# Products with values in two halves, the third score of the next group between them, and two projections side by side

### What does this kernel compute?

```python
q = (x @ wq.T).reshape(b, l, NH, HD)            # NH = 32, HD = 128
k_sel = k_cache[block_idx].reshape(-1, NKV, HD) # 16 blocks of 32 rows
v_sel = v_cache[block_idx].reshape(-1, NKV, HD)
k_full = jnp.concatenate([k_sel, k[0]], axis=0) # 512 + 64 keys
v_full = jnp.concatenate([v_sel, v[0]], axis=0)
...
scores = jnp.einsum('bhld,bhtd->bhlt', qh, k_full) / math.sqrt(HD)
attn = jax.nn.softmax(scores, axis=-1)
out = jnp.einsum('bhlt,bhtd->bhld', attn, v_full)
return out.transpose(0, 2, 1, 3).reshape(b, l, NH * HD) @ wo.T
```

### What was edited?

TensorE's order alone changes, and one semaphore is split. The products with the values of group k are made in two halves of nine key blocks; score 3 of group k + 1 moves from ahead of them to between the halves; projections 2 and 3 stand side by side, with score 2 behind them. The second load of values is waited for at key block 4. No matmul is added or taken away, and the orders of VectorE, ScalarE and GpSimd stay.

```diff
-        in_kt, in_va, in_vb, out_kv, out_x, out_r, in_r = (
-            sig(n, 16) for n in ("in_kt", "in_va", "in_vb", "out_kv", "out_x", "out_r", "in_r"))
+        in_kt, in_va, in_vb, out_kv, out_v, out_x, out_r, in_r = (
+            sig(n, 16) for n in ("in_kt", "in_va", "in_vb", "out_kv", "out_v", "out_x", "out_r", "in_r"))
...
-                        sp.dma_start(dst[g][:, a:16:4, :], src[32 * a:32 * a + 32, :, :]).then_inc(out_kv(("v", g)), 16)
+                        sp.dma_start(dst[g][:, a:16:4, :], src[32 * a:32 * a + 32, :, :]).then_inc(out_v(("v", g)), 16)
...
+                gate.wait_ge(out_v, ("v", g))
                 gate.wait_ge(out_kv, g)
...
-            def values(k):
+            def values(k, half):
 
                 n = sequence(k)
-                gate.wait_ge(p_low, 8 * k + 7)
-                gate.wait_ge(in_va, n)
-                gate.wait_ge(in_vb, n)
-                for a in range(4):
-                    out_place(a, (o_norm, (k, a)))
+                if half == 0:
+                    gate.wait_ge(p_low, 8 * k + 7)
+                    gate.wait_ge(in_va, n)
+                    for a in range(4):
+                        out_place(a, (o_norm, (k, a)))
+                else:
+                    gate.wait_ge(in_vb, n)
                 lo, hi = sorted((slot(k, 0), slot(k, 1)))
-                for b in range(KB):
+                for b in (range(KB // 2) if half == 0 else range(KB // 2, KB)):
+                    if b >= VEARLY:
+                        gate.wait_ge(in_vb, n)
                     s = (KB * n + b) % VSLOTS
...
                 if now:
-                    values(k)
+                    values(k, 0)
+                if after:
+                    score(8 * (k + 1) + 3)
+                if now:
+                    values(k, 1)
...
                 if now:
                     project(k, 2)
+                    project(k, 3)
                 if later:
                     score(8 * (k + 2) + 2)
-                if now:
-                    project(k, 3)
-                if later:
-                    score(8 * (k + 2) + 3)
```

More of the change, by code:

```diff
@@ L310, in decoder_kernel @@
         of_pool_dma = (in_gk, in_gv)
-        of_sp = (in_idx, in_cst, in_kt, in_va, in_vb, out_kv, out_x, out_r, in_r, in_bqk, *in_x, *in_raw, *in_first)
+        of_sp = (in_idx, in_cst, in_kt, in_va, in_vb, out_kv, out_v, out_x, out_r, in_r, in_bqk, *in_x, *in_raw, *in_first)
         ident = sb("ident", [128, 128])
@@ L714, in gather_k @@
                 if g >= 1:
-                    gate.wait_ge(out_kv, ("v", g - 1))
+                    gate.wait_ge(out_v, ("v", g - 1))
                 gather(kc_v, g, in_gk)
```

### Where does the old version spend its time?

The page is one execution under the profiler, slowest core; times in us unless marked ns, Lnnn a source line. Parts: engine busy times, 40 slices in busy tenths (PEclk is TensorE's granted clock), DMA queues, the critical chain, the costliest instruction groups (busy, mean ns, idle before and its releaser), DMA issues.

```text
span 3141.5 us, 68134 instructions
## 1 busy us (share of the span) xinstructions
PE 2900.7 (92%) x28800; PEld 2588.0 (82%) x28800; DVE 1825.0 (58%) x3225; ACT 1499.7 (48%) x3202; POOL 1486.2 (47%) x1260
## 2 busy tenths in 40 slices
PE   3799899999889899999999988999999999999997
PEld 3788788778778788888888877999999999999986
DVE  3466556556555565666666655565555566555567
ACT  3455455455455555555555553443434444333344
POOL 5566666666566566666666663221212321222124
PEclk7899999999999999999999999999999999999999
DMA  4242332331332431232123223111111111111101
GB/s 122 58 96 65 67 97 56 76 90 47 88 77 73 136 79 40 72 80 72 45 79 80 75 52 95 41 38 38 44 31 44 51 51 31 41 38 38 35 18 54
DMA packets 166984, 197.19 MB, mean 63 GB/s; under 512 B 83224, under 2 KB 93720, under 8 KB 166680
## 3 DMA queue, kind: packets, MB, share of 16 engines
q1 hardware_dynamic: 164632, 188.64, 21.9%
q0 software_dynamic: 2048, 4.20, 1.3%
HBM read 176.78 MB, written 15.99 MB: 61 GB/s over the span
## 4 chain that ended last, share of the span: by engine, by line
PE 45%; DVE 18%; DMA 17%; issue 9%; ACT 7%; SPq 3%; POOL 2%; DVEq 0%; ACTq 0%; POOLq 0%
PE big L1674 23%; PE bank L1674 12%; DMA kept_r<-rrec 11%; PE bank L1766 6%; DVE nmx L1292 5%; DMA rall<-kept_r 4%; DVE P L1298 4%; PE big L1766 3%; DVE rall L1310 2%; ACT P L896 2%; DVE xacc L1316 2%; DVE qTl L1287 2%; SPq L541 2%; ACT qTh L851 2%; ACT oTh L911 1%
## 5 line engine op out<-in xcount | busy, mean ns | idle before, releaser
L733 POOL TENSOR_TENSOR ptl<-P,pth 128x576 fp32r<-128x576 f32 x512 | 722.9, 1430 | 230.6 <-ACT pth L905 230.0
L896 ACT ACTIVATE P<-big,nmx 128x576 f32<-128x576 f32 x512 | 378.8, 740 | 327.3 <-DVE nmx L1292 325.0
L1766 PE MATMUL bank<-pth,vh 32*128 32x256 f32 x2304 | 389.5, 301 | 76.5 <-issue 44.1
L1298 DVE STREAM_TRANSPOSE P<-P 128x576 f32<-128x576 f32 x512 | 392.3, 767 | 83.9 <-ACT P L896 73.9
L1766 PE MATMUL bank<-pth,vl 32*128 32x256 f32 x2304 | 387.0, 297 | 23.3 <-issue 23.0
L1766 PE MATMUL bank<-ptl,vh 32*128 32x256 f32 x2304 | 384.7, 297 | 8.7 <-issue 8.6
L1766 PE MATMUL big<-pth,vh 32*128 32x256 f32 x2304 | 373.8, 302 | 9.5 <-issue 9.2
L1766 PE MATMUL big<-pth,vl 32*128 32x256 f32 x2304 | 368.5, 297 | 14.8 <-issue 14.6
L1292 DVE TENSOR_REDUCE nmx<-big 128x1 f32<-128x576 f32 x512 | 377.1, 746 | 7.7 <-PE big L1746 3.9
L1766 PE MATMUL big<-ptl,vh 32*128 32x256 f32 x2304 | 366.3, 296 | 13.4 <-issue 13.2
L905 ACT ACTIVATE pth<-P 128x576 fp32r<-128x576 f32 x512 | 348.5, 681 | 52.1 <-DVE P L1298 48.6
(11 more groups left out here) (280 smaller groups left out, 9208.2 us busy)
## 6 DMA issues: line engine op xcount, KB each, us to landing
rall<-kept_r SPq DMA_DIRECT2D x64, 512.0 KB
raw<-in_wo SPq DMA_DIRECT2D x64, 256.0 KB
raw<-in_wq SPq DMA_DIRECT2D x62, 256.0 KB
raw<-in_xWq SPq DMA_DIRECT2D x33, 256.0 KB
raw<-in_xWo SPq DMA_DIRECT2D x32, 256.0 KB
rawb<-in_xWo SPq DMA_DIRECT2D x32, 256.0 KB, 2.7
rawb<-in_xWq SPq DMA_DIRECT2D x31, 256.0 KB, 2.7
vh<-kept_vh SPq DMA_DIRECT2D x28, 224.0 KB, 4.1
```

Of the source, the lines that this page charges most:

```text
L733: pool.tensor_tensor(third_columns(ptl, i), blocks_of(i), f(third_columns(pth, i)), ALU.subtract).then_inc(p_low(i), 1)
L896: act.activation(P[:, i % PSLOTS, :].rearrange("p (k n) -> p k n", k=2), ps_s[i % 2][:, :, 0:HALF], ACT.Exp, bias=nmx[:, i % 8:i % 8 + 1], ...
L1298: dve.transpose(P[:, i % PSLOTS, :], P[:, i % PSLOTS, :]).then_inc(p_turned(i), 1)
L1766: m = pe.matmul(ps_o[a][:, 0:256], v[r, s, :], p[r, lo:hi + 1:hi - lo, b, :, :], start=first, stop=final)
```

### What were the times without the change?

| | before |
|---|---|
| median of 3 runs | 3150.07 us (3149.61 to 3153.13) |
| profiled execution, its own time | 3143.3 us |
| its span | 3141.5 us |
| mean granted clock of TensorE | 0.972 |
| busy: PE, weight loads, DVE, ACT, POOL | 92%, 82%, 58%, 48%, 47% of the span |

### Faster or slower?

New time over old: 1.0186, so slower.

| | before | after |
|---|---|---|
| median, first session | 3149.84 us (3140.06 to 3153.84, 10 runs) | 3205.32 us (3196.66 to 3223.16, 9 runs) |
| ratio | | 1.0186, 95% interval 1.0164 to 1.0208 |
| span of the profiled execution | 3141.5 us | 3200.3 us |
| busy: PE, DVE, ACT, POOL | 2900.7, 1825.0, 1499.7, 1486.2 us | 2906.4, 1831.5, 1500.5, 1487.2 us |
| time at a granted clock of 0.5 | 176.8 us | 207.9 us |

The change makes the kernel slower by 1.9%: 55.5 us between the medians, 58.8 us between the two spans; 118 us were forecast. (A session is one stretch of time in which kernels were timed side by side.) In a later session both kernels were timed again: 3124.17 us before, 3206.69 us after, ratio 1.0258 (1.0226 to 1.0291).

A forecast was written before the change was run, and what follows sets the result against it. TensorE's stream was taken to bound the kernel, busy 92% of the span. 3150 + 125 (chain) - 13 (given back) + 6 (switches) = 3268 us, 8 times in 10 within 3230 to 3300 us; slower with 94%.

The forecast's parts named there:

- Which wait stands at the start of the values: Ahead of each group's values: TensorE waits for VectorE's addition of projection 3, behind the maximum of score 2 and a turn.
- How long the chain is: From the start of the last score to the values: 3.3 us against 1.27 us, 2.0 us more in 62 groups, +125 us.
- What the pause gives back inside the values: Pause and score between the halves may let instructions arrive: say 10 us back, of 75.8 us of issue.
- Waits outside the values: Rest of each group: no term in the sum; score 3 was said to cost TensorE the same in either place.
- Going over to a full-size score and back in the middle of the values: Between the halves: two more switches between small and full matmuls, perhaps 0.1 us a group, +6 us.
- The second load of values: At the values: they start before the whole second load is in, giving back at most 7 us.
- GpSimd: Later maximum and turns of score 3 still end before the second half does, so nothing was added.

### Why the direction was right and the size was wrong

The main cause of the measured outcome, 1.9% slower (3149.8 to 3205.3 us), is a chain on VectorE that TensorE no longer covers. The first product with the values of a group needs the PSUM place of projection 3 free. VectorE adds that projection to the residual only behind the maximum of score 2 and a turn, and with the projections side by side score 2 is the last thing that TensorE does before the values. TensorE's wait for this addition went from 21.0 to 152.4 us, 62 times. With VectorE's addition put ahead of that maximum, and the rest of the change kept, the ratio to the kernel before was 1.0006 (0.9991 to 1.0021): the loss is gone. The loss was about half of the forecast because the pause cost 119 us in 60 groups and 57 us came back elsewhere; the forecast had 13 us coming back.

Point by point:

- **Which wait stands at the start of the values.** The prediction named the addition of projection 3, behind a maximum and a turn. Right.
- **How long the chain is.** The forecast was 3.3 us from the start of the last score to the values, 2.0 us more a group, 125 us in all. Measured: 1536.54 - 1533.27 = 3.27 us; the pause went from 27.6 to 146.7 us in 60 groups, 1.98 us a group. Right.
- **What the pause gives back inside the values. This step failed; it is the term that was mis-sized most.** The forecast took off 10 us for instructions that arrive meanwhile. The products with values themselves took 540.2 us in 60 groups before and 486.1 us after: 54 us. When both kernels were measured again in a later session it was 27.5 us (527.7 and 500.2 us), so the size is not fixed, but 10 us was too small both times. The holes between them, intervals of over 0.4 us with nothing to wait for, fell from 112.2 to 49.2 us, and from 102.7 to 60.4 us. That a pause closes them was shown by a kernel that has only a longer pause, with no reordering and no split: its holes were 37.4 us. The score between the halves closes some more, 56.5 against 87.5 us at an equal pause of 84 to 86 us, but going over to it and back costs as much. The prediction had the idle time in view and called it issue, but gave it a small guessed share in place of asking what it consists of. One long wait of 35.7 us at the very start hid in the 75.8 us of issue that it read, and 37.0 us more of issue, in another line of the same view, were not read with them.
- **Waits outside the values. This step failed too.** The forecast put them at nothing without a reason. The rest of the group gave back 36.1 us in 60 groups, and 42.2 us in the later session; in the waits of the whole run, scores wait 6.1 us for exponentials in place of 21.4, and projections 3.3 us for low parts in place of 10.3. The move of the score is not needed for the most of it: in the kernel with a longer pause alone the rest of the group took 1113.2 us, against 1140.6 and 1139.8 us in the two traces of the kernel before, while scores waited 21.4 us for exponentials as before and projections 2.3 us for low parts. That kernel ran in another session than the two traces, and what else shrank was not followed up.
- **Going over to a full-size score and back in the middle of the values.** The forecast was 0.1 us a group, 6 us. From the last matmul of one half to the first of the other is 1.20 us in an undisturbed group, of which 0.79 us is the score, so 0.4 us; with the disturbed groups it was 34.0 us in 60. This term was mis-sized the other way.
- **The second load of values.** Up to 7 us were forecast, and the 7.1 us of before are gone: the one wait left, 5.9 us, belongs to the first group. (The forecast's sum takes off 13 us for this and the 10 us of instructions together, where 7 and 10 make 17; with 17 it would have been 114 us.) The 1.98 us a group above is net of this; the wait for VectorE alone grew by 131.4 us, 2.12 us a group.
- **GpSimd.** The forecast added nothing for it. The values wait for its low parts once, 2.9 us, before and after. Right.
- **The clock.** It was not in the forecast. The time at the lower level grew from 176.8 to 207.9 us, worth at most half of the 31 us. It is inside the numbers above.

The sum: 119.1 - 54.1 + 34.0 - 36.1 = 62.9 us in 60 groups, and the spans differ by 58.8 us. The forecast of 118 us was the chain nearly alone. With 54 us in place of 10 for what comes back inside the values, it would have been 74 us; the two further misses, 36 us given back elsewhere and 34 us in place of 6 for going over and back, nearly cancel, which is luck.

What is shown and what is not. That VectorE's order makes the loss is shown. That a longer pause gives time back is shown by the kernel that has nothing else: its pause was some 140 us longer than in the traces of the kernel before, its span only 98.5 us longer (3202.2 against 3103.7 us, both of one session). What the holes are is shown for a third of them. TensorE's instructions come in blocks:

```profile
q8 instruction: 227, 3.72, 0.6%
```

These are 227 packets of 16,384 bytes. The trace of before has 58,103 instructions of TensorE, those for semaphores counted, and 227 times 256 is 58,112. Numbered in the order of the trace, one place in each 256 stands out: 24 of the 116 holes (37.3 of 112.2 us) end at the 193rd to 200th instruction of a 256, where 3% of the matmuls with values stand, and 21 of these 24 end 1.0 to 1.7 us after the end of such a packet, where 6% of all moments do. The same place stands out in the traces of all eight executions, with 13 of 37 holes (17.0 of 37.4 us) in the kernel with a longer pause alone. So about a third of the time in holes recurs with the blocks of 256 instructions. The others stand neither at this place nor, but for 6, behind a packet, and their cause is open. They are not chance: of the 116 holes 77 stand within two matmuls of a hole in the second trace of the same kernel, where some 5 would by chance. Why a longer pause closes holes of either kind was not shown.

The Trainium skill, "Runtime: NRT & Kernel Launch", section "Instruction fetch mechanics", tells of a refill in blocks of 16 KiB, 256 instructions, whose cost is mostly hidden. The size agrees with the packets; in the values of this kernel, where 216 matmuls and their weight loads pass in 6.47 us when undisturbed, the cost was not hidden at the 24 holes that recur with the blocks.

### What carries over to other kernels?

Before moving an instruction behind another in one engine's order, follow the buffer that the next stage claims and see what the releasing engine still has in front of the release; its order has to move along. A new pause ahead of a dense stretch with unexplained holes is not a full loss: here 57 of 119 us came back in one session and 34 of 117 us in another, and the same kernel without the pause was no faster than before. A difference of this size is to be compared with a trace of the kernel before from the same session. Idle time called issue is to be looked at by single instances, with the start of the program taken off, before it is given a share of the sum.

### What did the runs show of the hardware?

- A stream of small matmuls, 216 in 6.47 us with a weight load each, ran into holes of 0.4 to 4.0 us with no semaphore behind them, 112.2 us over the run, and fewer the longer TensorE had stood still beforehand (37.4 us with pauses of 2.7 us).
- A third of that time (37.3 us, 24 of 116 holes) fell on one place in every 256 of TensorE's instructions, which come in packets of 16,384 bytes; 77 of the 116 recurred within two matmuls of the same place in a second execution of the same kernel.
- A pause of 2.31 us in each group was enough for the granted clock to fall to 0.5 behind some of them: eight stretches between 1100 and 1850 us where there were two.
- The same two kernels differed by 1.86% in one session and by 2.58% in another, with intervals that do not meet; the kernel before, richer in holes, was the one that varied (3105.5, 3124.2 and 3149.8 us in three sessions), the changed one took 3205.3 and 3206.7 us in two.
